# Six FFN chunks instead of two between the last group's contexts, gates one tile later, last weight loads behind attention

## The diff under test

Between the contexts of the last group TensorE does six hidden chunks after each of the first three instead of two, 18 instead of 6 in all. VectorE multiplies these chunks by the gates one tile later: none after the first residual, six after each of the other three. GpSimd no longer loads w1 of experts 1 and 0 and w2 of expert 1 within the last two groups, but in one row behind the last layernorm of its group loop, ahead of w2 of expert 0. SyncE loads the first two tiles of x2 for the output (`load_x2`) after the stores of all x2 tiles, and not behind the first gates.

```diff
+FILL = (6, 12, 18)
 # TensorE, after each context of the last group
                     elif tl < 3:
-                        hidden(0, 2 * tl)
-                        hidden(0, 2 * tl + 1)
-
-            for p in range(6, 32):
+                        for p in range(FILL[tl] - 6, FILL[tl]):
+                            hidden(0, p)
+
+            for p in range(FILL[2], 32):
                 hidden(0, p)
 # VectorE, after each residual of the last group
-                    elif tl < 3:
-                        gate_hidden(0, 2 * tl)
-                        gate_hidden(0, 2 * tl + 1)
-            for p in range(6, 32):
+                    elif tl > 0:
+                        for p in range(FILL[tl - 1] - 6, FILL[tl - 1]):
+                            gate_hidden(0, p)
+            for p in range(FILL[2], 32):
                 gate_hidden(0, p)
 # GpSimd
                     if tl == 1:
-                        if gi >= 1:
+                        if 1 <= gi < NG - 1:
                             load_w2(g + 1)
-                        load_w1(g)
+                        if gi < NG - 2:
+                            load_w1(g)
+            load_w1(1)
+            load_w1(0)
+            load_w2(1)
             load_w2(0)
 # SyncE
             def load_x2(idx):
                 t = 4 * (7 - idx // 4) + idx % 4
-                if idx == 0:
-                    sp.wait_ge(e_rmm, q_job(7, 7) + 1)
...
                 if n == 28:
                     load_gates(0)
-                    load_x2(0)
-                    load_x2(1)
+            load_x2(0)
+            load_x2(1)
```

## The computation

```
x: (8, 4096, 1024) f32
h = layernorm(x)
q, k, v = h Wq^T, h Wk^T, h Wv^T
x = x + softmax(causal(q k^T / 32)) v
u = layernorm(x)
logits = normalize(u) . normalize(centroids) + u . w_route      # 8 experts
gates = softmax over the two largest logits, 0 elsewhere
out = x + sum_e gates[e] * (gelu(u w1[e] + b1[e]) w2[e] + b2[e])   # hidden 512 per expert
```

## Where the time went without the edit

| | before |
|---|---|
| time, median of 3 runs | 1724.3 us (1722.73 to 1724.4) |
| the profiled execution: its own time / span of its slowest core | 1723.79 us / 1722.2 us |
| spans of the 8 cores | 1716.1 to 1722.2 us |
| TensorE matmuls busy | 1664.3 us, 97% of the span |
| VectorE / ScalarE busy | 412.3 us (24%) / 369.9 us (21%) |
| the chain that ended last | TensorE 94%, DMA 5%, VectorE 1% |
| a load of one expert's w1 / w2, median from issue to landing | 24.5 us / 14.2 us |

### Profiler output for the unedited kernel

The page is one execution under the profiler, slowest core; times in us unless marked ns, Lnnn a source line. Parts: engine busy times, 40 slices in busy tenths (PEclk is TensorE's granted clock), DMA queues, the critical chain, the costliest instruction groups (busy, mean ns, idle before and its releaser), DMA issues.

```text
span 1722.2 us, 23224 instructions; the slowest of 8 cores (1716.1 to 1722.2 us)
## 1 busy us (share of the span) xinstructions
PE 1664.3 (97%) x8864; PEld 817.6 (47%) x8864; DVE 412.3 (24%) x1134; ACT 369.9 (21%) x678; POOL 93.8 (5%) x90
## 2 busy tenths in 40 slices
PE   4999999999999999994999999999999999999998
PEld 2445446556465655552444444444444444444443
DVE  4634001212131423453332202112011021120110
ACT  1333330220312122230312303104022031130220
POOL 2212000000010101110010000000000000000000
PEclk8999999999999999996999999999999999999999
DMA  9733002205142527579141120220211202202101
GB/s 195 191 96 89 23 1 62 62 22 120 31 99 74 103 76 165 102 173 239 38 130 56 50 74 25 74 73 1 98 49 50 74 25 74 73 13 91 45 13 61
DMA packets 75164, 133.91 MB, mean 78 GB/s; under 512 B 37016, under 2 KB 45336, under 8 KB 73008
## 3 DMA queue, kind: packets, MB, share of 16 engines
q1 hardware_dynamic: 59344, 109.34, 20.1%
q0 software_dynamic: 15712, 23.09, 9.0%
HBM read 113.49 MB, written 42.01 MB: 90 GB/s over the span
## 4 chain that ended last, share of the span: by engine, by line
PE 94%; DMA 5%; DVE 1%; POOL 0%; issue 0%; SPq 0%; ACT 0%; DVEq 0%; POOLq 0%; ACTq 0%
PE psC L361 25%; PE psB L381 13%; PE psA L381 13%; PE psC L289 9%; PE psA L314 4%; PE psA L313 4%; PE psB L289 4%; PE psB L315 4%; PE psC L275 4%; PE psB L236 3%; PE psA L236 3%; PE psB L275 2%; DMA x_scr<-xb 2%; PE psC L259 2%; DMA wv_s<-wvT 2%; DMA gbc<-g_scr 1%
## 5 line engine op out<-in xcount | busy, mean ns | idle before, releaser
L361 PE MATMUL psC<-lt,w 128*128 128x512 bf16 x2048 | 446.4, 380 | 5.1 <-DMA lt<-ln2t_scr 5.1
L361 PEld LDWEIGHTS psC<-lt,w 128*128 128x128 bf16 x2048 | 200.4, 98 | 250.0 <-issue 11.9
L696 ACT ACTIVATE hT<-psC,b1s 128x512 bf16<-128x512 f32 x256 | 176.4, 689 | 657.9 <-PE psC L361 657.9
L381 PE MATMUL psB<-w,hT 128*128 128x512 bf16 x1024 | 224.1, 379 | 0.0
L381 PE MATMUL psA<-w,hT 128*128 128x512 bf16 x1024 | 224.0, 379 | 0.0
L570 DVE TENSOR_TENSOR hT<-hT,gbc 128x512 bf16<-128x512 bf16 x256 | 108.7, 425 | 344.9 <-ACT hT L696 323.6
L313 PE MATMUL psA<-vK,pT 128*128 128x344 bf16 x528 | 163.8, 310 | 20.5 <-DVE xb L516 13.4
L314 PE MATMUL psA<-vK,pT 128*128 128x344 bf16 x528 | 163.9, 310 | 0.0
L315 PE MATMUL psB<-vK,pT 128*128 128x337 bf16 x528 | 162.8, 308 | 0.0
L289 PE MATMUL psC<-qb,xT 128*128 128x512 bf16 (+3 forms) x768 | 161.7, 363 | 0.0
L381 PEld LDWEIGHTS psB<-w,hT 128*128 128x128 bf16 x1024 | 98.9, 98 | 122.5 <-issue 5.9
(11 more groups left out here) (83 smaller groups left out, 989.5 us busy)
## 6 DMA issues: line engine op xcount, KB each, us to landing
xb<-x SPq DMA_DIRECT2D x64, 512.0 KB, 4.6
x_scr<-xb SPq DMA_DIRECT2D x32, 512.0 KB, 5.9
xo<-x_scr SPq DMA_DIRECT2D x32, 512.0 KB, 3.2
out<-xo SPq DMA_DIRECT2D x32, 512.0 KB, 2.6
w<-w1s POOLq DMA_DIRECT2D x8, 1024.0 KB, 24.5
ln2t_scr<-lnT SPq DMA_DIRECT2D x32, 256.0 KB, 5.9
w<-w2s POOLq DMA_DIRECT2D x8, 1024.0 KB, 14.2
lt<-ln2t_scr SPq DMA_DIRECT2D x8, 1024.0 KB, 5.0
```

Of the source, the lines that this page charges most:

```text
L361: mm = pe.matmul(psC[:, (hk % 2) * 512:(hk % 2) * 512 + 512], w1[:, kd, hc * 128:(hc + 1) * 128], lt[:, kd, :], start=(kd == 0), stop=(kd ...
L381: pe.matmul(pv[tl % 2][:, half * 512:(half + 1) * 512], lhs, w2[:, hc, half * 512:(half + 1) * 512], start=(p == 0), stop=False)
L696: s.activation(hT[:, hc, :], psC[:, (hk % 2) * 512:(hk % 2) * 512 + 512], AF.Gelu, bias=b1s[:, hc:hc + 1]).then_inc(e_ge, 1)
```

## Measured

The kernel now needs 1.3% less time.

The changed kernel takes 1700.78 us (median of 4 executions), the kernel before 1724.35 us (median of 4). The ratio is 0.9865, with a 95% interval of 0.9851 to 0.9879: 23.6 us faster, 1.4%. One execution of the changed kernel that was disturbed on two cores (1727.83 us; without it the median is 1700.68 us) is left out of the ratio, as such executions are in all comparisons here. The profiled execution took 1700.87 us; its slowest core spans 1699.3 us, the others 1695.0 us and more.

What follows compares the result with a forecast made beforehand. TensorE, busy 97% of the span, was taken to bound the kernel, so only idle time could be won: 25.6 + 3.5 = 29.1 us, less 5 remaining, gives 24 us and 1700 us, range 1693.5 to 1710.

Steps and rivals of the forecast that it cites:

- The third gap goes entirely: Before the last group's third context: 13.4 us, from program order on VectorE, closed by gates a tile later and twelve more chunks.
- The first two gaps are contention of transfers: Before the last group's first context and first FFN chunk: 7.1 and 5.1 us from DMA, shortened without the second-last expert's weight load.
- What remains of them: Before first context and first FFN chunk: 12.2 us shrink to about 4, with 1 us of slow clock left.
- The slow clock, 3.5 us before: TensorE after idle stretches in the last group: first two chunks lose 1.75 us, counted twice, 3.5 us in all.
- The sum: Idle time and slow clock in the last attention group: 29.1 us before, 5 left, so 24 us gained.
- The way to slower: Three weight loads at once stretch the gates' broadcast fourfold, delaying the fourth context: 10 us lost, about 1734 us, chance 0.05.
- The moved loads landed in time: Moved weights, needed 24 and 28 chunks into the FFN, over 40 us later, land in about 25 us each.

## Review

### Why the prediction was right

The forecast was 1700 us, and 1700.8 us were measured. The main cause: TensorE bounds this kernel, and between the last scores and the first output tile it stood idle for 25.6 us in three gaps on the slowest core (7.1 us before the first context of the last attention group, 5.1 us before the first FFN chunk, 13.4 us before the third context); the changed kernel leaves 5.8 us of them. Two parts of the change share this, and they add. With only the six chunks and their late gates the kernel took 1708.4 us (15.7 us less than before); with only the transfers moved it took 1716.1 us (8.0 us less); both together took 1700.8 us (23.6 us less).

*The third gap goes entirely.* This was right, and it is the largest term. Before, the third context waited 13.4 us, since its PSUM comes free with a residual that stood on VectorE behind a product with the gates, and the gates were still in flight. After, TensorE has no gap there on any core. The reason was half right. The prediction put the gap down to program order and closed it by taking the gates a tile later, with the added chunks as cover for the last wait. Three runs, all with the transfers moved, part the two. The gates a tile later and two chunks as before left a gap of 10.7 us, now ahead of the fourth context, and took 1712.6 us. Six chunks with the gates in their old tile took 1703.3 us and left no gap in the execution that was profiled (1701.8 us), although VectorE waited 19.2 us for the gates. With neither the kernel took 1716.1 us. So the chunks close the gap, for 12 to 13 us, and the later gates give room: without them the residual was done 0.9 us before TensorE asked for it. Their own worth was 3.5 us with two chunks; with six it is 2.5 us between the medians, which may be scatter.

*The first two gaps are contention of transfers.* This was right, and the load named in the prediction, that of the second-last expert, was the one. With nothing put back but the load of w1 of expert 1 in the second-last group, the kernel took 1708.8 us, and its gaps were 7.3 and 6.0 us on the slowest core. In the kernel before GpSimd issues that load at 756.9 us, and it takes 25.4 us to land. Under it a store of one normalized tile took 20.8 us (15.0 in the changed kernel, without it) and held up VectorE's copy and with it the masks for the first context; the group's input took 17.5 us to land (10.2 without it) and held up the first chunk. The issues between 755 and 770 us, of the kernel before, then of the changed one (KB each, us to landing):

```profile
w<-w1s POOLq DMA_DIRECT2D x1, 1024.0 KB, 25.4
...
ln2t_scr<-lnT SPq DMA_DIRECT2D x1, 256.0 KB, 20.8
...
lt<-ln2t_scr SPq DMA_DIRECT2D x1, 1024.0 KB, 17.5
```

```profile
ln2t_scr<-lnT SPq DMA_DIRECT2D x1, 256.0 KB, 15.0
...
lt<-ln2t_scr SPq DMA_DIRECT2D x1, 1024.0 KB, 10.2
```

The Trainium skill, DMA: Bandwidth & Descriptors, section "Issuing engines are not separate DMA queues", says that transfers run on the same 16 DMA engines and interleave, whichever engine started them. The trace agrees: a load of GpSimd's stretched transfers that SyncE had issued, from 10.2 to 17.5 us and from 15.0 to 20.8 us.

*What remains of them.* This was mis-sized a little: about 4 us of gap and 1 us of slow clock were forecast; 5.8 us and 1.7 us were measured. The first context still starts 1.8 us after the scores on all cores, now with no transfer ahead of its masks, and the group's input lands last: TensorE waits for it 1.3 to 5.1 us behind the first context, by core.

*The slow clock, 3.5 us before.* The prediction counted the 1.75 us that the first two chunks lost after an idle stretch twice. That was too low: it was 4.2 us. TensorE's granted clock shows in windows of the trace of the kernel before (us, then busy time and count of each engine, granted clock, DMA share, GB/s):

```profile
781.00:786.00 5.00, 0.00 (x1) 0.03 (x1) 3.61 (x10) 0.00 (x0) 0.67 (x1) 0.50 0.92 285
786.00:789.00 3.00, 3.00 (x8) 1.08 (x9) 0.00 (x0) 0.00 (x0) 2.16 (x3) 0.50 0.89 270
...
796.00:809.00 13.00, 0.06 (x1) 0.09 (x2) 2.35 (x6) 0.33 (x1) 0.00 (x0) 0.64 1.06 281
809.00:813.00 4.00, 4.00 (x13) 1.84 (x14) 3.35 (x10) 0.00 (x0) 0.00 (x0) 0.50 1.17 267
```

The figure ahead of the DMA share is the granted clock. It fell while TensorE stood idle (a mean of 0.64 over the third gap) and was 0.50, the 1.2 GHz level, in the work behind the second gap and again behind the third. Beside the 1.75 us of the first two chunks, the nine matmuls of the third context took 811.46 - 808.94 = 2.5 us where nine at 2.4 GHz take 9 x 0.145 = 1.3 (the twelve of the fourth context, 1.74 us from 815.77 us on, show the 0.145); the two chunks behind them lost 0.8 us, the first context 0.4. After the change, in the windows read, the clock is at 0.50 only around and behind the 4.0 us gap:

```profile
780.00:782.00 2.00, 2.00 (x6) 0.60 (x5) 0.00 (x0) 0.00 (x0) 2.00 (x4) 0.50 0.36 83
782.00:784.00 2.00, 1.95 (x9) 0.93 (x9) 0.00 (x0) 0.69 (x1) 0.77 (x2) 0.97 0.21 5
```

*The sum.* Gaps and slow clock were 25.6 + 4.2 = 29.8 us and are 5.8 + 1.7 = 7.5 us: 22.3 us, which the stretch itself shows (89.7 us before, 67.4 after). The forecast had 29.1 and 5, that is 24. That the point came out within 1 us is in part luck: another 0.5 us was gained ahead of the stretch, and the medians differ by 0.7 us more than the two profiled cores.

*The way to slower.* The prediction feared that three weight loads at once would stretch the broadcast of the gates to four times its 15.4 us. They did not: it took 13.3 us, and 12.8 to 15.7 us on the eight cores, against 13.7 to 17.0 before. The moved loads landed in time, the last of the three after 33 us where about 25 was forecast, and no chunk waited for one.

### What to carry to other kernels

When a wait for a transfer stands on the critical engine, count how much independent work that engine has ready and put enough of it in front; a reordering on the engine that only passes the wait along moves it to the next consumer. When several gaps end on different small transfers, look for one large load in flight above them all, and start it where its consumer still has time: here it was issued at 756.9 us in the kernel before, and the first chunk that needs it began at about 826 us in the changed kernel (815.5 us and six chunks of 1.73 us). Put back one transfer at a time to see which it is.

### What the runs showed of the hardware that was not expected

The 16 DMA engines were about equally busy with and without the load of w1, and moved less with it: half as much on the slowest cores. Windows from 765 to 775 us: the kernel before, then the changed kernel, then the changed kernel with only that load put back (the last two figures are the DMA share and GB/s):

```profile
765.00:775.00 10.00, 7.76 (x67) 5.00 (x64) 5.58 (x20) 3.74 (x9) 1.76 (x2) 1.00 1.08 147
```

```profile
765.00:775.00 10.00, 7.79 (x65) 4.88 (x64) 7.09 (x29) 3.33 (x7) 1.26 (x2) 1.00 1.10 273
```

```profile
765.00:775.00 10.00, 5.89 (x53) 3.78 (x52) 4.25 (x14) 3.33 (x7) 1.20 (x1) 0.92 1.07 134
```

On the eight cores the rate was 139 to 209 GB/s, then 261 to 296, then 134 to 220. The load of w1 reads f32 and writes bf16; whether its conversion, its piece size or its rows make the engines slow was not tried. And the issue of the group's input occupied SyncE's queue for 10.4 us before and for 10.3 us with the load put back, but for 2.2 us without it (8.3 to 10.6, 8.9 to 11.2 and 1.0 to 2.4 us on the eight cores). Here the next issue had to wait for a store anyway, so that no cost of its own shows.
